# Decoder layer on one core: the cross-attention steps of tile 0 run among the self-attention units of tile 1, in other PSUM banks; gate weights get their own memory

## What was changed

The heads of tile 0, the first norm, `cross_q(0)`, `cross_scores(0)`, their masks and exponentials and half of the transposed probabilities are called between units 19 and 31; their results go to banks 0 to 2, which are free once the maxima have ended. `heads_out` becomes four functions, and its shifts are added for all batches in one instruction of 512 elements in place of four of 128, for which the moving operand of `relative_values` is read in another order. The gate weights and w3 are loaded early, and h1 and h2 while units 24 to 31 run. The upper parts of the weights are written by ScalarE, the lower parts of the gates by GpSimd and those of h1 and h2 by VectorE. The mask is turned in four pieces for a tile. The order of the calls behind the units changes on all engines: `cross_q(1)` and `cross_scores(1)` stand behind the start of the first hidden layer, and the four gates of tile 1 stand together behind `hidden(1, 0, 3)`. GELU's output of the first hidden layer has two slots instead of four. The helpers that take a bank take it from `XS_BANKS`, `PT_BANKS`, `CT_BANK` and `XO_BANK` in place of `BANKS`.

```diff
@@ -76,16 +76,16 @@
 
 
 REL_FIRST = 2
-RV_AT = {17: (0, 0), 18: (0, 1)}
-PAIRS = [("rel", n) for n in range(2 * REL_GROUPS)]
-for _q in range(UNITS):
-    PAIRS.append(("unit", _q))
-    if _q in RV_AT:
-        PAIRS.append(("rv", 2 * RV_AT[_q][0] + RV_AT[_q][1]))
-PAIRS += [("rv", 2), ("rv", 3)]
+PAIRS = ([("rel", n) for n in range(2 * REL_GROUPS)] + [("unit", q) for q in range(UNITS)] + [("rv", 2), ("rv", 3)])
+
+
+
+PE_RV = (16, 17)
 
 
 def bank_of(what, n):
+    if what == "rv" and n < 2:
+        return 0
     return 3 + 2 * (PAIRS.index((what, n)) % 2)
...
@@ -132,6 +132,13 @@
         cpat = sb("cpat", [P, S // 2])
         x2T = sb("x2T", [P, 2, TOK], F32R)
 
+        with ExitStack() as life:
+            g_whole = sb("g_whole", [P, 2 * HID], stack=life)
+        g_lower = sb("g_lower", [P, 2 * HID], F32R)
+        g_part = [sb("g_upper", [P, 2 * HID], F32R), g_lower]
+        w3_sb = sb("w3_sb", [P, NO, D])
+        cT = sb("cT", [P, TOK])
+
 
         with ExitStack() as life:
             q_st = sb("q_st", [P, 2, 2, H, NP, B], BF16, stack=life)
...
@@ -177,14 +185,13 @@
             poth = sb("poth", [P, 2, K4, P], stack=life)
             table = sb("table", [P, T_WIDE], BF16, stack=life)
         vw_at = vw[:, 0:V_RUN].rearrange("p (v b h c) -> p v b h c", v=4, b=B, h=H)
-        W_ALL = 2 * HID + 2 * NO * HID
-        with ExitStack() as whole:
-            w_whole = sb("w_whole", [P, W_ALL], stack=whole)
-        w_part = [sb("w_lower", [P, W_ALL], F32R)]
-        w_part.insert(0, sb("w_upper", [P, W_ALL], F32R))
-        W1, W2, H1, H2 = 0, HID, 2 * HID, 2 * HID + NO * HID
-        w3_sb = sb("w3_sb", [P, NO, D])
-        cT = sb("cT", [P, TOK])
+        h_whole, h_part = [], []
+        for layer in range(2):
+            with ExitStack() as whole:
+                h_whole.append(sb(f"h_whole{layer}", [P, NO * HID], stack=whole))
...
@@ -326,6 +337,9 @@
             stack_parts(3)
             stack_parts(2)
             sp.dma_start(slide[:], relv).then_inc(ld_slide, 16)
+            sp.dma_start(g_whole[:, W1:W2], w1).then_inc(ld_gates, 16)
+            sp.dma_start(g_whole[:, W2:], w2).then_inc(ld_gates, 16)
+            sp.dma_start(w3_sb[:], w3.rearrange("(k p) o -> p k o", p=P)).then_inc(ld_w3, 16)
 
             def place_shift(f):
                 sp.wait_ge(negm_cut, B * (f + 1))
@@ -345,15 +359,12 @@
             for f in range(2):
                 sp.dma_start(xb[:, 0, 4 * f:4 * f + 4, :], x[f]).then_inc(ld_x_nat, 16)
             sp.dma_start(mask_in[0], mask[0]).then_inc(ld_mask[0], 16)
-            sp.wait_ge(pv_done, UNITS)
-            sp.dma_start(w_whole[:, W1:W2], w1).then_inc(ld_gates, 16)
-            sp.dma_start(w_whole[:, W2:H1], w2).then_inc(ld_gates, 16)
-            for c, h, done in ((H1, h1, ld_h1), (H2, h2, ld_h2)):
-                sp.dma_start(w_whole[:, c:c + NO * HID].rearrange("p (k o) -> p k o", k=NO),
-                             h.rearrange("(k p) o -> p k o", p=P)).then_inc(done, 16)
+            for layer, w in ((0, h1), (1, h2)):
+                sp.wait_ge(near_ready, B * G + 2 * G * (layer + 1))
+                sp.dma_start(h_whole[layer][:].rearrange("p (k o) -> p k o", k=NO),
+                             w.rearrange("(k p) o -> p k o", p=P)).then_inc(ld_h[layer], 16)
             sp.wait_ge(relv_ready, 4)
             sp.dma_start(mask_in[1], mask[1]).then_inc(ld_mask[1], 16)
-            sp.dma_start(w3_sb[:], w3.rearrange("(k p) o -> p k o", p=P)).then_inc(ld_w3, 16)
 
             for f, b0, n in ((0, 0, 4), (1, 0, 2), (1, 2, 2)):
                 t = 4 * f + b0
...
@@ -511,7 +520,12 @@
                     pe.wait_ge(border_kept, B * G * (f + 1))
                     if f == 0:
                         pe.wait_ge(slide_centred, 2)
-                pair_free("rv", 2 * f + half)
+                if f == 1:
+                    pair_free("rv", 2 * f + half)
+                elif half == 0:
+                    pe.wait_ge(nat_read, 2 * UNITS)
+                else:
+                    pe.wait_ge(relv_copied, 1)
                 bank = bank_of("rv", 2 * f + half)
                 for e in range(4):
                     kk = 4 * half + e
@@ -524,6 +538,7 @@
                             u = SLIDE_MID - 2 * (k + 3) - ip + (0, (P, -P)[f])[border]
                             p = Rx[f][:, :, ip, k - EXTRA[f]:k - EXTRA[f] + 4] if border else \
                                 R[f][:, :, ip * NP + k:ip * NP + k + 4]
+                            p = p.rearrange("p (h b) i -> p b h i", b=B)
...
@@ -563,18 +578,18 @@
                 pe.wait_ge(qT_copied, f + 1)
                 for b in range(B):
                     t = 4 * f + b
-                    last = mm(ps[:, BANKS[f][2 + b // 2], b % 2 * S:(b % 2 + 1) * S], qT[:, t * P:(t + 1) * P],
+                    last = mm(ps[:, XS_BANKS[f][b // 2], b % 2 * S:(b % 2 + 1) * S], qT[:, t * P:(t + 1) * P],
                               kT[:, b * S:(b + 1) * S], start=True, stop=True)
                     if b % 2:
                         last.then_inc(xs_ready, 1)
 
-            def turn_probabilities(f):
-
-                for b in range(B):
+            def turn_probabilities(f, n):
+
+                for b in range(2 * n, 2 * n + 2):
                     t = 4 * f + b
                     pe.wait_ge(xs_exp, t + 1)
                     for jh in range(2):
-                        last = turn(ps[:, BANKS[f][b // 2], (b % 2 * 2 + jh) * P:(b % 2 * 2 + jh + 1) * P],
+                        last = turn(ps[:, PT_BANKS[f][n], (b % 2 * 2 + jh) * P:(b % 2 * 2 + jh + 1) * P],
                                     sc[:, t, jh * P:(jh + 1) * P], ident)
                     if b % 2:
                         last.then_inc(pT_ready, 1)
...
@@ -670,54 +687,55 @@
                     turn_values(q // G - 1)
                 if q + AHEAD < UNITS:
                     natural(q + AHEAD)
+                if q == 22:
+                    turn_heads(0)
+                if q == 23:
+                    attention_out(0)
+                if q == 26:
+                    turn_x(0, 0)
+                if q == 27:
+                    cross_q(0)
                 if q >= 1:
                     values(q - 1)
-                if q in RV_AT:
-                    relative_values(*RV_AT[q])
-                if q == 25:
-                    turn_heads(0)
-                if q == 27:
-                    attention_out(0)
+                if q in PE_RV:
+                    relative_values(0, PE_RV.index(q))
+                if q == 28:
+                    cross_scores(0)
                 if q == 31:
-                    turn_x(0, 0)
+                    turn_probabilities(0, 0)
             values(UNITS - 1)
-            cross_q(0)
+            turn_probabilities(0, 1)
+            relative_values(1, 0)
+            cross_values(0)
+            relative_values(1, 1)
+            cross_out(0)
             turn_values(2 * B - 1)
-            pe.wait_ge(pv_kept, 2 * B)
-            cross_scores(0)
-            relative_values(1, 0)
-            turn_probabilities(0)
-            relative_values(1, 1)
-            cross_values(0)
-            cross_out(0)
-            keep_busy(4)
+            keep_busy(2)
+            turn_x(1, 0)
             turn_heads(1)
-            keep_busy(1)
-            turn_x(1, 0)
-            attention_out(1)
             gate(0, 0)
             gate(0, 1)
+            attention_out(1)
             gate(0, 2)
+            gate(0, 3)
             turn_x(0, 1)
-            gate(0, 3)
+            hidden(0, 0, 0)
             cross_q(1)
+            hidden(0, 0, 1)
             cross_scores(1)
-            hidden(0, 0, 0)
-            hidden(0, 0, 1)
-            turn_probabilities(1)
             hidden(0, 0, 2)
+            turn_probabilities(1, 0)
+            turn_probabilities(1, 1)
+            hidden(0, 0, 3)
             cross_values(1)
+            hidden(1, 0, 0)
             cross_out(1)
-            hidden(0, 0, 3)
-            hidden(1, 0, 0)
+            hidden(1, 0, 1)
+            hidden(1, 0, 2)
             turn_x(1, 1)
-            hidden(1, 0, 1)
-            gate(1, 0)
-            gate(1, 1)
-            hidden(1, 0, 2)
-            gate(1, 2)
-            gate(1, 3)
             hidden(1, 0, 3)
+            for o in range(NO):
+                gate(1, o)
             for o in range(NO):
...
@@ -848,11 +865,20 @@
             def gelu(layer, f, o):
                 ready, done, c = ((mid1_ready, mid1_done, COL_H1), (mid2_ready, mid2_done, COL_H2))[layer]
                 act.wait_ge(ready, NO * f + o + 1)
-                if layer == 0 and f == 1:
-                    act.wait_ge(mid1_cut, o + 1)
-                dst = gelu_out[:, o, :] if layer == 0 else hid3[:, f, o, :]
+                if layer == 0 and NO * f + o >= 2:
+                    act.wait_ge(mid1_cut, NO * f + o - 1)
+                dst = gelu_out[:, o % 2, :] if layer == 0 else hid3[:, f, o, :]
```

(229 more changed lines are left out.)

21 lines of the change are left out of this document (11 added, 10 removed).

## The computation

```python
# self-attention with clipped relative positions (65 offsets), keys and values
scores = einsum('bihd,bjhd->bhij', Q, K) / sqrt(8) + einsum('bihd,ijd->bhij', Q, rel_k[rel_idx]) / sqrt(8)
attn = softmax(scores)
ctx = einsum('bhij,bjhd->bihd', attn, V) + einsum('bhij,ijd->bihd', attn, rel_v[rel_idx])
x = layernorm(x + ctx @ Wo.T + b_o)
# cross-attention, one head of 128
q, k, v = x @ xWq.T + bq, context @ xWk.T + bk, context @ xWv.T + bv
attn = softmax(where(mask == 0, -1e9, q @ k.T / sqrt(128)))
x = layernorm(x + (attn @ v) @ xWo.T + bo)
# feed-forward network
h = silu((x @ w1.T) * s1) * ((x @ w2.T) * s2)
h = gelu((h @ h1.T) * sh1)
h = gelu((h @ h2.T) * sh2)
out = layernorm(x + (h @ w3.T) * s3)
```

## Where the time went without the edit

| what | value |
|---|---|
| median of 3 runs | 277.21 us (275.65 to 281.93) |
| profiled execution, its own time | 274.81 us |
| span of its profile | 273.0 us |
| mean granted TensorE clock | 0.914 |
| busy: PE, PEld, DVE, ACT, POOL | 227.8, 172.5, 182.6, 115.0, 60.5 us |
| PE busy from 175 to 200 us | 3.14, 3.27, 4.22, 5.00 and 1.86 us in five stretches of 5 us |
| PE busy from 220 to 240 us | 20.00 us |
| last values of unit 31 | start at 156.82 us, 0.43 us long |
| granted clock from 180 to 190 us | 0.66, then 0.50 |

### One profiled run, no edit

The page is one execution under the profiler, slowest core; times in us unless marked ns, Lnnn a source line. Parts: engine busy times, 40 slices in busy tenths (PEclk is TensorE's granted clock), DMA queues, the critical chain, the costliest instruction groups (busy, mean ns, idle before and its releaser), DMA issues.

```text
span 273.0 us, 5277 instructions
## 1 busy us (share of the span) xinstructions
PE 227.8 (83%) x2170; PEld 172.5 (63%) x2170; DVE 182.6 (67%) x395; ACT 115.0 (42%) x177; POOL 60.5 (22%) x108
## 2 busy tenths in 40 slices
PE   2967898886999989898359879848689899999992
PEld 1556676664777867666347655616357788889882
DVE  6991988887999974234954715795897764735304
ACT  1573655561545455555236326202336414542220
POOL 6033022221431331001301460422510020000202
PEclk9977999997999997999859789985979999999998
DMA  5889693000000001040000065300000000000101
GB/s 159 226 269 306 213 293 131 0 17 15 2 5 2 2 7 25 2 146 10 0 2 0 2 195 191 115 0 1 2 1 0 0 0 2 0 0 2 38 0 38
DMA packets 11719, 16.54 MB, mean 61 GB/s; under 512 B 1432, under 2 KB 8856, under 8 KB 11288
## 3 DMA queue, kind: packets, MB, share of 16 engines
q1 hardware_dynamic: 11696, 16.22, 19.2%
HBM read 12.34 MB, written 3.87 MB: 59 GB/s over the span
## 4 chain that ended last, share of the span: by engine, by line
PE 47%; DVE 29%; SPq 7%; DMA 6%; issue 4%; ACT 4%; POOL 2%; POOLq 0%; DVEq 0%
PE ps L633 16%; DVE mq L1076 7%; PE ps L478 6%; PE ps L497 4%; PE ps L618 4%; PE ps L527 4%; DVE catt L1118 4%; DVE R L1099 3%; DMA q_st<-q_way 3%; SPq L294 3%; DVE q_st L1032 3%; PE ps L504 3%; PE ps L644 2%; DVE mr L1079 2%; DMA k_way<-k_part 2%
## 5 line engine op out<-in xcount | busy, mean ns | idle before, releaser
L1076 DVE TENSOR_REDUCE mq<-ps 128x2 f32<-128x512 f32 x64 | 41.0, 683 | 9.4 <-PE ps L452 9.2
L633 PE MATMUL ps<-hid,w_upper 128*128 128x512 f32 x128 | 40.0, 394 | 0.6 <-DVE w_lower L1185 0.6
L478 PE MATMUL ps<-q_st,k_st 128*128 128x128 bf16 x256 | 34.8, 293 | 2.2 <-DMA q_st<-m_way 2.2
L478 PEld LDWEIGHTS ps<-q_st,k_st 128*128 128x128 bf16 x256 | 25.8, 113 | 9.3 <-issue 5.2
L787 ACT ACTIVATE poth<-ps 128x512 f32<-128x512 f32 x32 | 19.0, 593 | 27.5 <-DVE ps L1096 27.2
L633 PEld LDWEIGHTS ps<-hid,w_upper 128*128 128x128 f32 x128 | 23.6, 188 | 5.9 <-issue 0.9
L633 PE MATMUL ps<-hid,w_lower 128*128 128x512 f32 x64 | 25.0, 390 | 0.0
L1099 DVE TENSOR_TENSOR R<-ps,R 128x512 f32<-128x512 f32 x32 | 22.1, 689 | 3.4 <-PE ps L478 3.3
L452 PE MATMUL ps<-k_st,q_st 128*64 128x256 bf16 x256 | 23.2, 297 | 1.2 <-DMA k_st<-k_way 0.8
L1096 DVE TENSOR_TENSOR ps<-ps,Rx 128x128 f32<-128x128 f32 x32 | 9.5, 296 | 21.3 <-PE ps L478 21.3
L497 PE MATMUL ps<-R,vw 128*32 128x128 f32 x256 | 15.0, 310 | 9.5 <-DVE pvs L1104 9.1
(11 more groups left out here) (135 smaller groups left out, 416.7 us busy)
## 6 DMA issues: line engine op xcount, KB each, us to landing
k_st<-k_way SPq DMA_DIRECT2D x4, 512.0 KB, 5.3
w_whole<-in_h SPq DMA_DIRECT2D x2, 1024.0 KB, 9.0
q_st<-q_way SPq DMA_DIRECT2D x4, 256.0 KB, 5.1
k_st<-k_way SPq DMA_DIRECT2D x4, 256.0 KB, 5.9
q_way<-q_part SPq DMA_DIRECT2D x4, 192.0 KB, 4.2
k_way<-k_part SPq DMA_DIRECT2D x2, 384.0 KB, 3.7
slide<-in_relv SPq DMA_DIRECT2D x1, 768.0 KB, 8.2
xT_sb<-in_xT SPq DMA_DIRECT2D x2, 256.0 KB, 3.6
```

Source lines behind the costliest of these rows:

```text
L478: last = mm(ps[:, at, k * P:(k + 1) * P], k_st[:, b // 2, h, b % 2, jh * P:(jh + 1) * P], queries(f, b, h), start=True, stop=True)
L633: last = mm(ps[:, BANKS[f][o], :], w_part[m][:, c:c + P], hid[f][:, layer, a, k, :], start=(k == 0 and n == 0), stop=(k == NO - 1 and n == 2))
L1076: v.tensor_reduce(mq[:, at, h:h + 2], ps[:, n % 2, :].rearrange("p (h j) -> p h j", h=2), AX.X, ALU.max).then_inc(nat_read, 1)
```

## Expected

TensorE was taken to bound the units of tile 1 and the stretch behind the first hidden layer's start, a VectorE-led chain the stretch between. 3 - 8.5 + 6.6 = +1.1 us on 277.2 gave 278 us, between 269.5 and 284.

## Timing with the edit

Run time went up by 2.9%.

| | before | changed |
|---|---|---|
| median | 276.43 us (275.41 to 281.93, 4 runs) | 283.09 us (282.65 to 284.17, 4 runs) |
| ratio to before | | 1.0294, 95% interval 1.0246 to 1.0343 |
| profiled execution, and its span | 274.81, 273.0 us | 282.74, 281.0 us |
| mean granted TensorE clock | 0.914 | 0.888 |

The ratio and its interval compare fast executions alone (the one of 281.93 us before is a slow one), so the ratio is not the quotient of the two medians.

A forecast was written before the change was run, and what follows sets the result against it.

The forecast's parts named there:

- 3 us more among the self-attention units of tile 1: Units of tile 1: heads about 3 us less, cross steps about 3.5 us, masks and exponentials about 2.5 us more.
- 8.5 us less between their last values and the first hidden layer: Last values to first hidden layer: cross steps and gate weights' cuts leave; about 40 us instead of 48.5.
- 6.6 us more behind it: Behind the first hidden layer's start: 2.4 us moved query and scores, about 3.7 idle at gates, 0.5 at transposed probabilities.
- The prediction had 3.7 us: Grouped gates of tile 1: TensorE 1.36 us each, VectorE about 1.9, no hidden layer covering; about 3.7 us new idle time.
- Predicted 2.4: Behind the first hidden layer's start: query and scores of tile 1 stand in TensorE's full stretch, 2.4 us more.
- the step that failed: Stretch behind the first hidden layer's start: 2.4 us moved matmuls plus idle times of about 3.7 and 0.5, sum 6.6 us.
- 0.5 us for the probabilities: Behind the first hidden layer's start: 0.5 us of new idle time at the transposed probabilities.
- The prediction had named that wait: Ahead of the first gate: it stands behind turn_heads(1), so behind tile 1's divided heads; no separate size given.
- The prediction's way to a faster kernel: Cross steps fill TensorE's existing waits among the units, tail shrinks by all 15 us: about 267 us; chance of faster 0.28.

## Afterwards

### Why the kernel got slower where no change was predicted

The prediction expected 278 us, no change by the 2% measure: 1.1 us more than before, as 3 us more among the self-attention units of tile 1, 8.5 us less between their last values and the first hidden layer, and 6.6 us more behind it. The kernel took 283.1 us against 276.4, 2.9% more. In the two profiles the three terms are 1.7, -5.8 and 10.0 us, and 2.1 us more lie ahead of them. So the waits of the last stretch were foreseen, but what they cost was put too low, and what the stretch ahead of it gains was put too high.

**Main cause.** The change loses its time in the order of the calls behind the gates of tile 0. From the first hidden matmul to the end it takes 77.2 us where it took 67.2. With that order alone put back, and the rest of the change left in, the kernel took 277.0 us, 1.0048 times before (0.999 to 1.0105), and that stretch 67.9 us; 3.4 of the 9.3 us went into a later start of the stretch, and 5.9 were left. The rest of the change gains and costs about the same.

**What the 10 us are made of.** Read from the chain of waits of both kernels (the parts add up to 10.2):

- 3.7 us: the four gates of tile 1 stand together, from 235.5 to 244.6 us, where two pairs took 5.4 us. A gate is 1.36 us for TensorE and about 1.85 us for VectorE, and no matmuls of a hidden layer lie between. In the kernel before, this move alone cost 3.1 us. Another 0.6 us came here; the trace has ScalarE do a GELU and then load SiLU's table for 1.28 us before its first SiLU, which was not run on its own. The prediction had 3.7 us. It was right in the mechanism; that the size agrees so well owes something to the 0.6 us of ScalarE, which it had not named.
- 2.3 us: query and scores of tile 1 moved from a time when TensorE waited anyway to one in which it was full. Predicted 2.4.
- 3.9 us: the lowered clock behind the waits. The first 12 hidden matmuls took 4.84 us at a mean of 0.58, where 12 took 2.9 us before, and the 48 matmuls behind the gates 12.80 us instead of 10.9. **This is the step that failed.** The prediction priced the new idle time by its own length and the matmuls behind it at the full clock, in its sum of 6.6 us for this stretch. With filler matmuls in the waits ahead of the first hidden layer the clock stayed at 1.00 and the 12 took 2.74 us, which shows the cause. The second of the two is not fixed: in the profiles of the kernel before with its gates together, and of the one with fillers, the clock held behind the four gates and the 48 matmuls took 11.17 us. What decides it is open.
- 1.2 us at the transposed probabilities, which wait for the exponentials since only one block of 12 hidden-layer matmuls stands between them and the scores, and 0.9 us won back at the cross values. The prediction had 0.5 us for the probabilities.

The Trainium skill, TensorE: Matmul & The Clock Gate, What's actually happening, says that the array's clock passes a gate with two rates, 1.2 and 2.4 GHz, set by how busy the array has been. The trace agrees: 0.58 behind waits of 3.25 and 4.05 us, 1.00 when they were filled.

**The tail ahead of the first hidden layer was over-credited.** From the end of the last values to the first hidden matmul the prediction had about 40 us, and it took 42.7, where 48.5 stood before: 5.8 us gained instead of 8.5. (In the kernel before with a smaller scratch area it took 46.5 us, so the gain may be as small as 3.8 us.) This is the second term that was mis-sized. The cross steps left the stretch, but the way to the first gate then went over others. GpSimd turned the mask of tile 1 (4.5 us from 172.5 us on) ahead of the deviation of tile 0's second norm, which the prediction had not seen. With the mask moved behind it the first gate came 1.3 us earlier, and the kernel took 281.9 us. And the first gate, whose inputs are ready at 182.1 us, starts at 186.8, behind the transposes of tile 1's heads. The prediction had named that wait. With the heads behind the first gate it started 4.5 us earlier, counted from the last values, the hidden layer 2.0 us earlier, and the kernel took 280.2 us; the other 2.5 us became a wait of VectorE for the second gate's SiLU. Before took 277.2 us beside the first of these two kernels and 275.8 us beside the second, so differences of 1 to 2 us between kernels that were not run side by side are uncertain.

**The units were a little better than predicted**: 1.7 us more from TensorE's last transpose of the negated maxima to the last values of the last unit, not 3. The prediction's way to a faster kernel was that the cross steps cost nothing among the units and that the tail, the stretch up to the first hidden layer, shrinks by 15 us. The first half was not far from true. The second was not, because other waits, for VectorE's heads and GpSimd's mask and norm, took the place of the cross steps there.

**The start.** 2.1 us of the 8.0 between the two spans lie ahead of TensorE's last transpose of the negated maxima, and 2.3 us already ahead of the first one (34.43 us before, 36.74 us changed). Up to there the calls are the same; the loads that the change issues earlier come only at 39.0 us. Two kernels with the start of before, one with its gates together and one with a smaller scratch area for DMA, reach the last transpose at 100 to 101 us too, as the changed kernel does. The one profile of before was early there. What makes one execution early is open. The medians differ by 6.7 us.

### What to carry to other kernels

When work is moved out of a wait, ask what the wait still waits for, and when work is grouped, compare one item's time on each engine of its loop: here 1.36 us on TensorE against 1.85 on VectorE needs other matmuls between. Add to a new idle time of TensorE the slower matmuls that may follow it, 1.9 us in each of two places here, and read the granted clock of the stretch behind the wait, not only of the wait. Compare stretches from mark to mark in several traces before a difference at the start is put down to the change.

### What the runs showed of the hardware

- The clock behind equal waits differs from one execution to another: 48 matmuls behind the four gates took 12.80 us in the changed kernel (granted 0.68 in the first 5.4 us) and 11.17 us, at 1.00, in the one with filler matmuls further ahead, though TensorE idled 0.85, 0.20 and 2.05 us among the gates in both.
- VectorE took longer while GpSimd was adding. Ahead of the first hidden layer of the changed kernel a conversion of 512 elements took 0.94 us and a subtraction 1.64 us, between 199.9 and 202.5 us, while GpSimd did an addition and a multiplication from 199.3 to 202.0; the same two took 0.43 and 0.69 us at 197.0 us, with only GpSimd's short norm instructions beside them. In the kernel before, a subtraction of 1,024 elements took 2.17 us beside the same two GpSimd instructions and 1.23 us without them. No run moved GpSimd's work away, so the cause is read from the times alone.
- One instruction of 512 elements adds a shift in 0.76 us on VectorE; four of 128 took 1.15 us.
- ScalarE's change from GELU to SiLU took 1.28 us, and the SiLU started 0.01 us behind the load, at 237.55 us. The Trainium skill, ScalarE: Activation LUTs, What ACT_TABLE_LOAD costs, states about 1283 ns for the load, which agrees, and a drain of about 1380 ns besides, which does not show here: GELU ended at 236.24 us and the load began at 236.26.
